# Edge messages of a tensor product made four chunks at a time, and row loads moved to GpSimd

## The edit

In the tensor product all VectorE instructions but the last group's take four chunks. The products of vector and attributes are written to the message blocks 3, 5 and 7, summed into block 1 in two additions, and blocks 3, 5 and 7 are written again with their own values in the next group's turn; only that last step raises `s_msg`. The ring of gathered rows has 16 slots for 12, released four at a time. The PSUM banks are cleared by eight ScalarE instructions instead of one of VectorE. In the last stage GpSimd issues the row loads that SyncE issued.

```diff
 last_stage, SyncE:
-                for g in range(T // STORE):
-                    for of in SPREAD:
-                        sp.dma_start(net.x[of, STORE * g:STORE * (g + 1), :],
-                                     tiles_of(net.x_kept, STORE * g)[of]).then_inc(s_x[g], 16)
+            @block.gpsimd
+            def _(pool):
+                for g in range(T // STORE):
+                    for of in SPREAD:
+                        pool.dma_start(net.x[of, STORE * g:STORE * (g + 1), :],
+                                       tiles_of(net.x_kept, STORE * g)[of]).then_inc(s_x[g], 16)
 tensor_product_edges:
-    DUO = 2
-    SRC, WEIGHT_GROUPS, HOT_GROUPS = 12, 3, 12
+    SRC, WEIGHT_GROUPS, HOT_GROUPS = 16, 3, 12
...
-                    if c % DUO == 0 and c >= SRC:
-                        pool.wait_ge(s_msg, c - SRC + DUO)
+                    if c % PER_C == 0 and c >= SRC:
+                        pool.wait_ge(s_msg, c - SRC + PER_C)
                         carry_wait(pool, s_idle)
...
-                dve.memset(banks[0:P, :], 0.0).then_inc(s_zero, 1)
...
-                gates = []
-                for n in range(DUOS):
-                    first_dot(n)
-                    gated(n, gates)
-                    by_scalar(n)
-                    next_dot(n, 1)
-                    by_vector(n)
-                    next_dot(n, 2)
-                    by_attr(n)
-                    by_dot(n)
+                def scale_vector(g):
+                    n, m, w, v, attr = views(g)
+                    dve.wait_ge(s_weight[g % WEIGHT_GROUPS], 16 * (g // WEIGHT_GROUPS) + 16)
+                    for c in range(PER_C * g, PER_C * g + n):
+                        dve.wait_ge(s_src[c % SRC], 16 * (c // SRC) + 16)
+                    dve.tensor_tensor(m[:, :, 3:8:2, :], v[:, :, 1:4, :], attr, ALU.mult).then_inc(s_scaled, 1)
+                def by_scalar(g):
+                    n, m, w, v, attr = views(g)
+                    dve.tensor_tensor(m[:, :, 0:BLOCKS:8, :], w[:, :, 0:2, :], v[:, :, 0:1, :].broadcast_to([Q, n, 2, MUL]),
+                                      ALU.mult).then_inc(s_part, 1)
+                def add_two(g):
+                    n, m, w, v, attr = views(g)
+                    dve.wait_ge(s_scaled, g + 1)
+                    dve.tensor_tensor(m[:, :, 1, :], m[:, :, 3, :], m[:, :, 5, :], ALU.add).then_inc(s_two, 1)
+                def by_vector(g):
+                    n, m, w, v, attr = views(g)
+                    dve.tensor_tensor(m[:, :, 2:8:2, :], w[:, :, 2:3, :].broadcast_to([Q, n, 3, MUL]), v[:, :, 1:4, :], ALU.mult)
+                def add_third(g):
+                    n, m, w, v, attr = views(g)
+                    dve.wait_ge(s_two, g + 1)
+                    dve.tensor_tensor(m[:, :, 1, :], m[:, :, 1, :], m[:, :, 7, :], ALU.add).then_inc(s_dot, 1)
+                def by_attr(g):
+                    n, m, w, v, attr = views(g)
+                    dve.wait_ge(s_part, g + 1)
+                    dve.wait_ge(s_dot, g + 1)
+                    dve.tensor_tensor(m[:, :, 3:8:2, :], m[:, :, 8:9, :].broadcast_to([Q, n, 3, MUL]), attr,
+                                      ALU.mult).then_inc(s_msg, n)
+                def by_dot(g):
+                    n, m, w, v, attr = views(g)
+                    dve.wait_ge(s_dot, g + 1)
+                    dve.tensor_tensor(m[:, :, 1, :], w[:, :, 3, :], m[:, :, 1, :], ALU.mult)
+                for g in range(GROUPS_C):
+                    k = g - RING_C // PER_C
+                    if k >= 0:
...
                         dve.wait_ge(s_sum, gates[k % WPI] & COUNT_BITS)
+                    scale_vector(g)
+                    if g:
+                        by_attr(g - 1)
+                    add_two(g)
+                    by_scalar(g)
+                    add_third(g)
+                    by_vector(g)
+                    by_dot(g)
+                by_attr(GROUPS_C - 1)
...
-                act.wait_ge(s_zero, 2)
-                act.sem_inc(s_open, BANKS)
+                act.wait_ge(s_zero, 1)
+                for b in range(BANKS):
+                    at = (b + 1) % BANKS * 512
+                    act.activation(banks[0:P, at:at + 512], nothing[:, 0:1].broadcast_to([P, 512]), ACT.Copy).then_inc(s_open, 1)
```

More of the change, by code:

```diff
@@ L1847, in tensor_product_edges @@
     BLOCKS, BANKS = 9, 8
-    DUO = 2
-    SRC, WEIGHT_GROUPS, HOT_GROUPS = 12, 3, 12
-    DUOS, QUADS = CHUNKS // DUO, PAIRS // BLOCK
+    SRC, WEIGHT_GROUPS, HOT_GROUPS = 16, 3, 12
+    QUADS = PAIRS // BLOCK
     row_w = BLOCKS * MUL
-    assert CHUNKS % DUO == 0 and PER_C == 4 and DUO * (CHUNKS // DUO) == CHUNKS and GROUPS_C * PER_C * Q <= EPAD
+    assert PER_C == 4 and GROUPS_C * PER_C * Q <= EPAD
     with net.phase("tp") as ph:
@@ L1858, in tensor_product_edges @@
         hot = [ph.sb(f"hot{r}", [Q, BLOCK, HOT_W]) for r in range(HOT_GROUPS)]
-        dot = ph.sb("dot", [Q, 2 * DUO, MUL])
         nothing = ph.sb("nothing", [P, 1])
@@ L1862, in tensor_product_edges @@
         s_weight, s_hot = [ph.sem(f"weight{r}") for r in range(WEIGHT_GROUPS)], [ph.sem(f"hot{r}") for r in range(HOT_GROUPS)]
-        s_dot, s_part, s_msg, s_sum = ph.sem("dot"), ph.sem("part"), ph.sem("msg"), ph.sem("sum")
+        s_scaled, s_two, s_dot, s_part = ph.sem("scaled"), ph.sem("two"), ph.sem("dot"), ph.sem("part")
+        s_msg, s_sum = ph.sem("msg"), ph.sem("sum")
         s_zero, s_copied, s_open = ph.sem("zero"), ph.sem("copied"), ph.sem("open")
@@ L1912, in _ @@
                 dve.memset(nothing[:, :], 0.0).then_inc(s_zero, 1)
-                dve.memset(banks[0:P, :], 0.0).then_inc(s_zero, 1)
[L1915 to L1924, removed]
-                    dve.wait_ge(s_weight[g % WEIGHT_GROUPS], 16 * (g // WEIGHT_GROUPS) + 16)
[L1926 to L1942, removed]
+                def chunks_of(g):
+                    return min(PER_C, CHUNKS - PER_C * g)
@@ new lines, in views @@
+                def views(g):
+                    n, at = chunks_of(g), PER_C * g
+                    m = msg[:, at % RING_C:at % RING_C + n, :, :]
+                    w = weight[g % WEIGHT_GROUPS][:, 0:n, 0:4 * MUL].rearrange("p c (b n) -> p c b n", n=MUL)
+                    v = src[:, at % SRC:at % SRC + n, :].rearrange("p c (b n) -> p c b n", n=MUL)
+                    attr = weight[g % WEIGHT_GROUPS][:, 0:n, 4 * MUL + 1:4 * MUL + 4]
+                    return n, m, w, v, attr.unsqueeze(3).broadcast_to([Q, n, 3, MUL])
@@ L1943, in gated @@
+                for g in range(GROUPS_C):
+                    k = g - RING_C // PER_C
+                    if k >= 0:
                         if k % WPI == 0:
-                            gates[:] = load_values(dve, net.gate_of_group[:, k:min(k + WPI, GATES)], PAIRS, least=1)
+                            gates = load_values(dve, net.gate_of_group[:, k:min(k + WPI, GATES)], PAIRS, least=1)
                         dve.wait_ge(s_sum, gates[k % WPI] & COUNT_BITS)
[L1947 to L1973, removed]
```

## What the kernel has to compute

```python
xg0 = y0[edge_src]                      # 64 scalars of the source node
xg1 = y1[edge_src]                      # 64 vectors of 3
w_a, w_b, w_c, w_d = ...                # 4 x 64 weights of each edge
mid0 = w_a * xg0 * ea0
mid1 = w_b * einsum('euc,ec->eu', xg1, ea1) * INV_SQRT3
mid2 = (w_c * xg0)[:, :, None] * ea1[:, None, :]
mid3 = (w_d * ea0)[:, :, None] * xg1
agg = segment_sum(concatenate([mid0, mid1, mid2, mid3]), edge_dst)
out = x + (agg in four blocks @ lin2 weights, scaled, plus a self term)
```

## Baseline

| | before |
|---|---|
| median of 3 runs | 5496.56 us (5495.99 to 5512.16) |
| profiled execution, its own time | 5479.85 us |
| its span | 5478.2 us |
| busy in the span: TensorE / VectorE / GpSimd / ScalarE | 78% / 63% / 65% / 22% |
| VectorE busy, 4500 to 4700 us | 199.00 us of 200 |
| GpSimd busy, 4500 to 4700 us | 153.19 us of 200 |
| TensorE busy, 4500 to 4700 us | 162.15 us of 200, granted clock 0.87 |
| DMA in the same stretch | 0.80 busy, 254 GB/s |

### One profiled run, no edit

One profiled execution on the slowest core, in us unless ns is written; L12 is line 12 of the kernel. 1 busy time (PEld: TensorE's weight loads), 2 busy tenths in 40 slices (PEclk: granted clock), 3 DMA queues, 4 the chain that ended last, 5 costly groups with the idle time before them and its releaser, 6 DMA issues. The chain is left out here.

```text
span 5478.2 us, 89632 instructions
## 1 busy us (share of the span) xinstructions
PE 4260.8 (78%) x17582; PEld 2923.0 (53%) x17582; DVE 3431.2 (63%) x11968; ACT 1188.6 (22%) x3593; POOL 3536.1 (65%) x3824
## 2 busy tenths in 40 slices
PE   4687777777999986777777877776666678888887
PEld 3555555555899974555555555554433533333336
DVE  8466666668111137555555555555555699999995
ACT  1422222223222224222222252221000500000002
POOL 0177777774666641777777747777776177777771
PEclk9888999998999999888999988898777898899999
DMA  6255555552999983555555536666554587887875
GB/s 191 68 148 149 149 149 151 152 152 70 350 336 338 336 259 88 148 148 149 149 151 152 151 112 200 202 205 189 162 162 151 161 253 254 255 256 251 255 254 160
DMA packets 682230, 1043.24 MB, mean 190 GB/s; under 512 B 199791, under 2 KB 528545, under 8 KB 681064
## 3 DMA queue, kind: packets, MB, share of 16 engines
q0 software_dynamic: 171264, 453.80, 28.4%
q1 hardware_dynamic: 266633, 415.82, 24.0%
q10 hardware_dynamic: 243904, 168.82, 10.0%
HBM read 800.86 MB, written 242.87 MB: 191 GB/s over the span
## 5 line engine op out<-in xcount | busy, mean ns | idle before, releaser
L793 POOL DMA_INDIRECT agg_msg<-table,src_c x2346 | 2222.5, 947 | 714.4 <-issue 693.1
L815 DVE TENSOR_TENSOR acc<-acc,banks 125x256 f32 x2496 | 1052.0, 421 | 872.8 <-PE banks L891 850.0
L891 PE MATMUL banks<-agg_msg,agg_hot 128*125 x3328 | 1079.8, 432 | 443.9 <-SPq L983 327.8
L891 PEld LDWEIGHTS banks<-agg_msg,agg_hot 128*125 128x125 f32 x3328 | 651.2, 209 | 793.0 <-issue 687.6
L1905 POOL DMA_INDIRECT tp_src<-table,src_c x782 | 779.5, 997 | 361.4 <-issue 127.7
L2001 PE MATMUL banks<-x_res,tp_hot 128*125 x1664 | 834.1, 656 | 202.9 <-DVE x_res L1967 125.6
L891 PE MATMUL banks<-agg_msg,acc 128*125 x1664 | 598.1, 482 | 283.2 <-SPq L983 226.2
L2001 PEld LDWEIGHTS banks<-x_res,tp_hot 128*125 128x125 f32 x1664 | 330.6, 206 | 705.7 <-issue 704.8
L891 PEld LDWEIGHTS banks<-agg_msg,acc 128*125 128x125 f32 x1664 | 350.3, 231 | 512.4 <-issue 460.4
L803 DVE TENSOR_SCALAR agg_hot<-iota_i,dst_p 128x126 f32<-128x126 f32 x1664 | 516.4, 312 | 29.2 <-PEq L1043 29.2
L871 PE MATMUL banks<-agg_fc,agg_hid 128*128 128x256 f32 x1572 | 492.1, 396 | 1.3 <-ACT agg_made L920 1.3
(11 more groups left out here) (328 smaller groups left out, 5323.9 us busy)
## 6 DMA issues: line engine op xcount, KB each, us to landing
edge_rows<-agg_made ACTq DMA_DIRECT2D x262, 390.0 KB, 3.2
x_res<-edge_rows SPq DMA_DIRECT2D x196, 520.0 KB
acc<-in_L_w_laid_dram SPq DMA_DIRECT2D x162, 512.0 KB
acc<-in_L_gnn_w_dram SPq DMA_DIRECT2D x162, 512.0 KB
kept_hots<-acc ACTq DMA_DIRECT2D x208, 252.0 KB, 2.8
tp_hot<-kept_hots SPq DMA_DIRECT2D x208, 252.0 KB
agg_msg<-table,src_c POOLq DMA_INDIRECT x2346, 2.9
table<-tab_out SPq DMA_DIRECT2D x40, 560.0 KB
```

The costliest lines, as they stand in the source:

```text
L793: pool.indirect_dma_start(out=msg[:, c % RING_C, 0:D], out_offset=None, in_=table[:, :], in_offset=bass.IndirectOffsetOnAxis(ap=net.src_c[ ...
L815: dve.tensor_tensor(row, row, bank[0:P, 0:D], ALU.add).then_inc(s_add, 1)
L891: pe.matmul(net.bank[w % BANKS][0:P, 0:sums], hot[(WPI * i + w) % HOTS][:, 0:P], node_row(msg, slots[w]), start=True, stop=True).then_inc( ...
```

## Timing with the edit

Slower: a run takes 1.6% more time than it did.

| | before | changed |
|---|---|---|
| median, us | 5496.27 (5486.08 to 5512.16, 4 runs) | 5586.81 (5569.55 to 5597.29, 4 runs) |
| ratio | | 1.0165, 95% interval 1.0138 to 1.0192 |
| span of the profiled execution | 5478.2 | 5567.9 |
| first to last gather of the product, start to start | 1016.5 | 1102.6 |
| busy time of the 782 gathers | 779.5 | 865.6 |

The kernel became 1.65% slower. The difference of the spans is 89.7 us: 3.3 us lie ahead of the first gather, where nothing was changed, 86.1 us between the first and the last gather, and 0.3 us behind it.

The account below looks back on a forecast made before the run. The prediction took GpSimd's 782 gathers to become the bound of the tensor product in VectorE's place. 38 us gained there and 11 us in the last stage gave 5496.6 - 38 - 11 = 5447 us, range 5424 to 5476.

Parts of the forecast that it names:

- VectorE sets the pace before: Tensor product: VectorE takes 1009 us for 391 chunk pairs; changed, 4.2 us for four chunks against 5.17, some 825 us.
- GpSimd becomes the bound: Tensor product: GpSimd, issuing 782 gathers, sets the pace instead of VectorE; the stage gains 1009 - 971 = 38 us.
- A gather costs 0.947 us plus 0.295 us of issue: Tensor product: gathers priced as in the aggregations, 782 x 1.242 = 971 us.
- Messages one group later and the 16-slot rings: Tensor product: messages appear one group later, but the 16-slot rings cover that; about 1 us either way.
- The last stage gains 11 us: Last stage: with row loads on GpSimd, VectorE's 15.4 us wait for its output store mostly goes; 11 us counted.
- The way to slower was TensorE's clock: Tensor product: bursts of four keep TensorE's clock low, matmuls 0.68 us, about 5605 us; chance of slower 0.04.

## Looking back

### Why the prediction was wrong

The prediction was 5447 us, in a range of 5424 to 5476; measured were 5586.81, slower by 1.65% where faster was forecast.

**The main cause.** In the product stage GpSimd's indirect gathers became the bound, and the change made them slower: 1.107 us each on average instead of 0.997, which over 782 gathers is 86.1 us, out of 89.7 us between the two spans. A gather that starts while VectorE is inside an instruction with two SBUF inputs stands until this instruction ends; one that starts within 0.02 us of the instruction's own start does not (269 of these beside instructions of 512 or 768 elements, none over 0.96 us). The change made these instructions up to 768 elements long (0.87 us to the next start) where they had been at most 384 (0.47 us). With the same work cut into instructions of at most 384 elements the mean gather fell to 1.046 us and the kernel to 5529.84 us; with each instruction doing one chunk of its four, and so the messages of the other three left out, it fell to 0.964 us and the kernel, in one run, to 5462.42 us. That both inputs must lie in SBUF is borne out by a comparison at the same length: beside 256 elements with one input in PSUM no gather of 620 took more than 0.963 us, and beside 256 elements with both in SBUF 48 gathers took 1.16 to 1.18 us.

The Trainium skill, "SBUF — State Buffer", section "Who interferes with whom", has this rule: a VectorE instruction with two SBUF inputs contends with a GpSimd instruction that reads SBUF, since its second input comes through a shared read interface. Its section "Summary: rules for kernel authors" adds that the second one to issue blocks until the first finishes. The trace agrees for the gathers: one caught 0.2 us into a 768-element instruction took 1.59 us, one caught at 0.8 us 0.97, and one that started with the instruction 0.95. For VectorE it agrees only in small part: an instruction that starts while a gather runs is not held for the rest of the 0.95 us (in the changed kernel the 768-element instruction of `by_attr` took 0.951 us in the median when it started inside a gather and 0.985 us when it started together with one). That it is the reading of the gather's row numbers from SBUF which waits was not tried. The same section "Who interferes with whom" reports a probe in which a `tensor_tensor` did not stall a DMA; for these indirect gathers it does, and the measurement decides.

Step by step:

- *VectorE sets the pace before, and needs about 4.2 us for four chunks afterwards instead of 5.17.* The cost is right: 4.30 us from group to group where it doesn't wait. It then waited 246.4 us for gathered rows. That VectorE alone set the pace before is only half of it: GpSimd, too, was full, with no gap over 0.31 us between its 782 gathers, and took 2.58 us for two of them, as VectorE for its two chunks.
- *GpSimd becomes the bound.* Right: VectorE waits for its rows, and TensorE for VectorE. But it stood at its limit already, so the stage could gain only if each gather became shorter.
- *A gather costs 0.947 us plus 0.295 us of issue, as in the aggregations, so 971 us for 782.* This is the step that failed. From first to last gather there are 1102.6 us, 1.107 us for a gather and 0.305 us to the next. The price came from a stage where VectorE's instructions beside the gathers have one input from PSUM (`acc<-acc,banks`), or take one tensor and a value for each partition (`agg_hot<-iota_i,dst_p`); there 2,346 gathers stay between 942 and 1,005 ns. In the product all instructions of several hundred elements have both inputs in SBUF. The row of the kernel before said so already: its gathers there took 997 ns, not 947, and the prediction gave no reason for the 50 ns. Only where VectorE's instructions have at most 192 elements and it is often idle (three messages in four left out) does the stage come near the forecast, at 990.7 us and 5462.42 us in all.
- *Messages one group later and the 16-slot rings cost about 1 us either way.* The slots and counts in fours, put alone into the kernel before, left it at 1.0004 of its time (interval 0.9982 to 1.0026). The later publishing was not tried by itself; the kernels in which the gathers became shorter have it too.
- *The last stage gains 11 us.* Missed: the store's wait fell from 15.4 to 7.8 us as forecast in kind, but TensorE's first transposes, which wait for the weights, start 6.6 instead of 4.0 us after the first weight load is issued, and from that load to the end the stage took 89.8 us instead of 91.0. A microsecond here means little: the same stage took 88.1 to 103.8 us in three profiles with the loads on SyncE. With only the row loads put back on SyncE the kernel took 5580.49 us, not to be told from 5586.81.
- *The way to slower was TensorE's clock, at about 5605 us.* The time came near this number by coincidence, and not in this way: TensorE's busy time was 834.2 us after 834.1, its granted clock 0.91 from 4900 to 5100 us as before, and its extra idle time is waiting for messages.

### What to carry to other kernels

Take the price of a GpSimd gather from a stretch where VectorE does the same kind of instruction, not only the same gather. Where gathers are near the bound, VectorE's instructions with two SBUF inputs should be kept short: fewer and longer ones save VectorE its fixed cost (here four chunks went from 5.17 to 4.30 us), but lengthen each gather that they catch. Before an engine off the path is sped up, see how far the next one is from its limit, gaps between its instructions included: before the change GpSimd spent 0.997 + 0.30 us on each gather of a stage whose 782 gathers took 1016.5 us, which is all of it.

### What the runs showed of the hardware

- The wait is linear and ends with the vector instruction: gathers took 0.95 us when free, up to 1.75 us beside instructions of 768 elements, up to 1.34 us with the same work in 384, and up to 1.16 us beside the 192-element instructions of the kernel that leaves out three messages in four.
- Who starts first decides, and the gather's own claim is short: a gather that starts 0.03 to 0.06 us into a 768-element instruction takes 1.71 to 1.75 us, one that starts within 0.02 us of it 0.95, and then the vector instruction takes 0.03 us longer (0.985 us instead of 0.951).
- A few gathers don't fit: in the kernel before, 12 of 782 took 1.37 to 1.62 us. They stand 83 us apart, each some 1.7 us after VectorE has been idle for 0.5 us; that is every 16 groups of four chunks, where the kernel reads its next 16 gate values. Ten of them start 0.15 to 0.21 us into a 384-element instruction that has a 128-element one with two SBUF inputs behind it, and 12 others start 0.15 to 0.16 us into the 384-element instruction that is followed by one of 64 elements and take 1.21 to 1.23 us. The 0.2 us between them is what the 128-element instruction takes to the next start, as if the gather stood through it too. Why it would is open.
- GpSimd and VectorE fall into step: in the changed kernel 152 of the gathers from 4400 to 5400 us start 0.3 us (to the nearest 0.1) into the same instruction and take 1.49 to 1.50 us. In the lines shown from 4444.06 to 4448.36 us, three gathers fill VectorE's 4.30 us for a group that needs four. In the kernel before, the step was kind to the gathers: about four in ten took 1.02 to 1.04 us and most others 0.95 to 1.01.
- Issuing 20 plain row loads from GpSimd took 14.1 us, and from SyncE 22.2 us, with no gain in the length of the stage that shows.
